# An attention and feed-forward block on eight cores: operands prepared by head group at the start, the feed-forward order changed at the end

## The chip, the cores and the metric

One Trainium2 chip, all 8 cores. Each core works alone on 2 of the 16 batches; nothing is exchanged. The metric is the device time in microseconds (us) of the slowest core, the median of several executions. The engines are TensorE (PE, with its weight loads as PEld), VectorE (DVE), ScalarE (ACT), GpSimd (POOL) and SyncE (SP). Each engine works off its own list of instructions in the order written; semaphores hold it back.

## What is computed

For each batch, x and ctx are 256 x 256. Cut to what matters:

```python
q, k, v = layernorm(x), ctx, ctx                  # 16 heads of 16 columns
scores = einsum('bhqd,bhkd->bhqk', qh, kh) / 4
scores = where(abs(i - j) > 64, -inf, scores)     # a band of 64 to each side
y = softmax(scores) @ vh, heads side by side
x = x + y @ W_proj.T + b_proj
n = layernorm(x)
x = x + (silu(n @ wg.T) * (n @ wu.T)) @ wd.T      # hidden 768, weights int / 127
```

## The kernel before

There are B = 2 batches of 256 rows, so NT = 4 row tiles of 128 (0 and 1 are batch 0, 2 and 3 batch 1), and 16 heads a batch, taken four at a time: G = 8 groups, 0 to 3 of batch 0 and 4 to 7 of batch 1. The order on each engine is written out by hand, and nothing reorders it.

**Operands.** For precision q and k are each split in two float16 numbers, a high part (`qparts[..., 0]`, `kparts[..., 0]` and a copy) made on ScalarE (`q_high`, `k_high`) and a low part, the value less its high part (`q_low`, `k_low`). q comes from `stats`, `variance`, `root` (ScalarE), a reciprocal and `norm` (xn1); k is ctx itself. Batch 1's k low half is made on GpSimd (`k_low(1)`), after the two loads of the gate weights and before `vals` is filled with ones (L255) and with ctx (`values`).

**Attention, by group g.** TensorE turns the parts of the group's heads (`turn_parts(g)`, L585) into PSUM; `stacking(g)` copies them to `stack` (L414 on VectorE; group 1 on ScalarE, L350). `scores(g)` (L606 to L626) gives scores whose only use is their maximum. VectorE takes the maxima, `max_inner(g)` (L425) and `max_outer(g)` (L421); TensorE turns them (`neg_turn(g)`, L652); VectorE copies them (`neg_copy(g)`, L430). `scoresT(g, 0)` and `scoresT(g, 1)` (L678, L682) make the transposed scores less the maxima for two heads each, `exps` (L314) takes them to `probs` on ScalarE, and GpSimd cuts the band out (`mask(g)`, L265; the last group's masks are added on TensorE instead, `masksT`, L661). `sum_heads(g)` (L702) multiplies with `vals`, and `heads_copy(g)` (L318, group 6 on VectorE, L437) takes the result. TensorE's loop step k is: scores(k), sum_heads(k-3), scoresT(k-1, 0), turn_parts(k+2), neg_turn(k), scoresT(k-1, 1). Before the first of these it multiplies the identity with itself 18 times (`warm_up(FILL_START)`, L787, two rows of the trace each), and twice again (`FILL_STEP`) before `neg_turn(0)`.

**After the heads.** `heads_turn` (L721), `divide` (L441, L443), `y_turn`, `yT_copy`, `project` (L741), `residual1` (L449), then the second layernorm (`spread2`, `root2` on GpSimd, L274, `norm2`), `x2_turn` (L563), `x2_high` (L327) and `x2_low` (L466).

**Feed-forward.** 13 units n: six blocks of 128 hidden columns for each batch, the last one in two halves. A unit is `gate_up(n)` (L767, 8 matmuls), `silu(n)` (L334), `hidden(n)` (L474), `hidden_high(n)` (L339), the low part (L288 on GpSimd for batch 0, L480 on VectorE for batch 1) and `down(n)` (L780). Batch 1's first unit is n = 6 and needs x2 of batch 1.

## Time and profile before

| | |
|---|---|
| median of 3 runs | 78.79 us (78.4 to 79.38) |
| the profiled execution | 77.68 us; span of its slowest core (core 4) 76.1 us |
| cores of that execution | 74.5 to 76.1 us |
| busy, core 4 | PE 62.2 us (82%), DVE 46.7, ACT 36.3, POOL 31.3 |
| chain that ended last | PE 59%, DVE 12%, issue 10%, ACT 7%, DMA 6%, POOL 1% |

Rows of a timeline begin with start and duration; the bracket at the end is the idle time of the engine before the row and who ended it. Where equal instructions are merged, xN counts them. Times are from the span's start on that core, core 4 if no other is named. Between the span and the device time of the profiled execution lie 1.6 us.

### The profile page before, as it was taken

Reading aid. Unit: us, or ns where it says so; the run is one execution under the profiler, and the core shown is the slowest. Engines: PE = TensorE matmul, PEld = TensorE weight load, DVE = VectorE, ACT = ScalarE, POOL = GpSimd, SP = SyncE. Lnnn points to the kernel's source line nnn. Section 1 sums busy time; section 2 is a strip of 40 time slices with the busy share of each in tenths; the row PEclk is TensorE's granted clock in tenths of the full one; section 3 lists DMA queues with packets and bytes.
Section 4 is the critical chain, followed back from the end, with each engine's and each line's share of the span. In section 5 each row is a group of like instructions: output and inputs, shape, how many; then the busy total and the mean of one; then the engine's idle time right before and its main releaser. Section 6 shows DMA issues by size and latency. Waiting matters only on the chain.

```text
span 76.1 us, 2669 instructions; the slowest of 8 cores (74.5 to 76.1 us)
## 1 busy us (share of the span) xinstructions
PE 62.2 (82%) x952; PEld 45.5 (60%) x952; DVE 46.7 (61%) x112; ACT 36.3 (48%) x86; POOL 31.3 (41%) x65
## 2 busy tenths in 40 slices
PE   0899549778699999998798799677999959999830
PEld 0899438455456656665564466363788847879510
DVE  0806988886966667666583404866377553287850
ACT  3403918538364656565606465805336372385600
POOL 4800678000969797979090830120014745000000
PEclk9999999999999999999999999999999999999999
DMA  0499198000035152535000000000000000003003
GB/s 0 87 297 316 58 103 110 2 4 9 0 18 94 14 90 24 96 11 101 0 0 9 0 0 0 0 0 9 0 0 0 0 0 4 9 0 138 0 11 127
DMA packets 2316, 3.31 MB, mean 43 GB/s; under 512 B 256, under 2 KB 1664, under 8 KB 2304
## 3 DMA queue, kind: packets, MB, share of 16 engines
q0 software_dynamic: 864, 1.18, 12.1%
q1 hardware_dynamic: 1440, 1.97, 8.3%
q8 instruction: 8, 0.13, 0.8%
q14 instruction: 4, 0.03, 0.1%
HBM read 3.80 MB, written 0.52 MB: 57 GB/s over the span
## 4 chain that ended last, share of the span: by engine, by line
PE 59%; DVE 12%; issue 10%; ACT 7%; DMA 6%; POOL 1%; DVEq 0%; ACTq 0%; POOLq 0%
PE psum L767 13%; PE psum L702 7%; DMA X<-x 6%; PE psum L780 5%; PE psum L741 5%; PE psum L678 5%; PE psum L585 4%; PE psum L721 3%; PE psum L619 3%; PE psum L682 3%; PE psum L625 2%; PE psum L606 2%; PE psum L652 2%; DVE xn L393 1%; DVE mv L389 1%
## 5 line engine op out<-in xcount | busy, mean ns | idle before, releaser
L265 POOL TENSOR_SCALAR_AFFINE_SELECT probs<-probs 128x256 f32<-128x256 f32 (+2 forms) x32 | 14.2, 481 | 12.2 <-ACT probs L314 12.2
L314 ACT ACTIVATE probs<-psum 128x384 f32<-128x384 f32 x32 | 14.0, 488 | 8.4 <-PE psum L682 8.2
L425 DVE TENSOR_REDUCE neg<-psum 128x4 f32<-128x768 f32 x8 | 7.6, 955 | 2.4 <-PE psum L626 2.4
L334 ACT ACTIVATE gs<-psum 128x256 f32<-128x256 f32 (+1 forms) x13 | 4.8, 366 | 8.8 <-PE psum L767 8.5
L787 PE MATMUL psum<-ident 128*128 128x128 f32 x40 | 6.8, 344 | 2.2 <-POOL ident L226 2.2
L474 DVE SCALAR_TENSOR_TENSOR hf<-psum,gs 128x256 f32<-128x256 f32 (+1 forms) x13 | 5.1, 401 | 5.0 <-ACT gs L334 4.9
L288 POOL TENSOR_TENSOR hl<-hf,hh 128x256 f16<-128x256 f32 x6 | 4.0, 671 | 9.4 <-ACT hh L339 8.2
L787 PEld LDWEIGHTS psum<-ident 128*128 128x128 f32 x40 | 6.4, 255 | 2.2 <-issue 2.1
L702 PE MATMUL psum<-probs,vals 128*32 128x192 f32 x128 | 6.7, 330 | 0.4
L780 PE MATMUL psum<-wdT,hh 128*128 128x256 f16 x24 | 5.9, 271 | 1.2 <-POOL hl L288 0.8
L678 PE MATMUL psum<-negT,pick 64*128 64x192 f16 x64 | 5.7, 247 | 1.2 <-DVE negT L430 0.9
L767 PE MATMUL psum<-xh,wgT 128*128 128x256 f16 (+1 forms) x26 | 6.1, 264 | 0.6 <-DVE xl L466 0.6
L318 ACT ACTIVATE heads<-psum 128x256 f32<-128x256 f32 x7 | 2.7, 384 | 7.9 <-PE psum L702 7.7
L414 DVE COPY stack<-psum 128x1024 f16<-128x1024 f16 x7 | 4.8, 690 | 2.5 <-PE psum L585 2.4
L767 PE MATMUL psum<-xl,wgT 128*128 128x256 f16 (+1 forms) x26 | 6.1, 264 | 0.0
L767 PE MATMUL psum<-xl,wuT 128*128 128x256 f16 (+1 forms) x26 | 6.1, 265 | 0.0
L767 PE MATMUL psum<-xh,wuT 128*128 128x256 f16 (+1 forms) x26 | 6.1, 264 | 0.0
L780 PE MATMUL psum<-wdT,hl 128*128 128x256 f16 x24 | 5.9, 272 | 0.0
L339 ACT ACTIVATE hh<-hf 128x256 f16<-128x256 f32 (+1 forms) x13 | 5.1, 396 | 1.5 <-DVE hf L474 1.5
L421 DVE TENSOR_REDUCE neg<-psum 128x4 f32<-128x512 f32 x8 | 5.4, 681 | 0.0
L682 PE MATMUL psum<-stack 64*128 64x192 f16 x64 | 5.4, 243 | 0.0
L678 PEld LDWEIGHTS psum<-negT,pick 64*128 64x128 f16 x64 | 2.1, 94 | 5.0 <-issue 4.9
(93 smaller groups left out, 148.4 us busy)
## 6 DMA issues: line engine op xcount, KB each, us to landing
X<-x SPq DMA_DIRECT2D x2, 256.0 KB, 4.8
ctxs<-ctx SPq DMA_DIRECT2D x2, 256.0 KB, 5.0
out<-yo SPq DMA_DIRECT2D x4, 128.0 KB, 2.0
wgT<-wg POOLq DMA_DIRECT2D x2, 192.0 KB, 4.8
wuT<-wu POOLq DMA_DIRECT2D x2, 192.0 KB, 3.4
wdT<-wd POOLq DMA_DIRECT2D x2, 192.0 KB, 3.8
wpT<-wp SPq DMA_DIRECT2D x1, 256.0 KB, 5.4
bias_all<-bias SPq DMA_DIRECT2D x1, 128.0 KB, 5.2
```

Source lines behind the costliest of these rows:

```text
L265: nc.gpsimd.affine_select(out=p, in_=p, compare_op=ALU.is_ge, fill=0.0, base=base, pattern=[[0, size], [step, n]], channel_multiplier=cm). ...
L314: nc.scalar.activation(probs[:, n], bank_st(n)[:, 0:2 * BAND], ACT.Exp, scale=DH ** -0.5).then_inc(s_P, 1)
L339: nc.scalar.activation(hh[:, b, j, lo:hi], hf[:, n % GU_BUF, lo:hi], ACT.Copy).then_inc(s_hh, 1)
L421: nc.vector.tensor_reduce(max_into(g, 0), bank_outer.rearrange("p (c j k) -> p c j k", c=2, j=2), AX_X, ALU.max, negate=True).then_inc(s_m ...
L425: nc.vector.tensor_reduce(max_into(g, 1), psum[:, INNER:INNER + 2, 0:2 * BAND].rearrange("p c (j k) -> p c j k", j=2), AX_X, ALU.max, nega ...
L474: nc.vector.scalar_tensor_tensor(out=hf[:, n % GU_BUF, lo:hi], in0=bank_gu(n)[:, T + lo:T + hi], scalar=WSCALE * HSCALE, in1=gs[:, n % GU_ ...
L678: mm(bank_st(n + c)[:, q * BAND:(q + 1) * BAND], pick[rows(c), j], negT[rows(c), g % 2, q * WINDOW:q * WINDOW + BAND], start=q == 0 and no ...
L682: last = mm(bank_st(n + c)[:, q * BAND:(q + 1) * BAND], k_of(g, c, j)[:, q * P:(q + 1) * P], q_of(g, c, j)[:, q * WINDOW:q * WINDOW + BAND ...
L702: last = mm(psum[VW * r:VW * (r + 1), bank_sums(g), q * WINDOW:q * WINDOW + BAND], vals[:, b * QT + q, h0 + r, :], probs[:, GROUP * g + r, ...
L767: last = mm(bank_gu(n)[:, half * T + lo:half * T + hi], w[:, u, j * P:(j + 1) * P], part[:, b, u, lo:hi], start=u == 0 and v == 0, stop=u ...
L780: last = mm(bank_down(b * QT + q), part[:, b, j, q * P:(q + 1) * P], wdT[:, j, :], start=j == 0 and v == 0 and (b == 1 or q == 0), stop=j ...
L787: mm(psum[:, SUMS, 0:P], ident[:], ident[:], start=True, stop=True)
```

## The change

At the start: the operands of batch 0 are made in two pieces, first the four heads of group 0 (`FIRST`), then the other twelve (`OTHERS`), on ScalarE and on VectorE, and `stacking(0)` stands between the low halves of the two. Groups 1 and 2 are stacked on ScalarE. Batch 1 is taken out of the start: its k high halves (`k_high1`) are made after the first two exponentials, its statistics after `max_outer(0)`, its root no longer on ScalarE but on GpSimd by a power of -1/2, its q high halves after group 0's exponentials, its q low halves on GpSimd. `norm1` of batch 1 stands after `neg_copy(1)`. In TensorE's list the first run of identity products is 14, two more follow `turn_parts(0)`, one stands before `neg_turn(0)`, and `turn_parts(4)` moves behind `scoresT(1, 1)`. At the end: `sum_heads(5)` goes ahead of the masks, both last `heads_copy` are on ScalarE ahead of its table load, the second `divide` ahead of `x2_low(0)`, `y_turn(3)` and `project(2)` ahead of `gate_up(0)`, `root2(1)` behind the first instead of the second low part, `norm2(1)` one unit earlier, `x2_turn(1)` behind `gate_up(4)`, and every `down(n)` stands behind `gate_up(n + 3)`.

```diff
-FILL_START, FILL_STEP = 18, 2
+FILL_START, FILL_TURN, FILL_STEP = 14, 2, 1
...
-                    pool.wait_ge(s_kh, b + 1)
+                    pool.wait_ge(s_kh1, 1)
...
-                pool.wait_ge(s_ql, QT)
+                pool.wait_ge(s_ql0, 2)
                 k_low(1)
                 nc.gpsimd.memset(vals[:, :, :, DH:VW], 1.0).then_inc(s_ones_v, 1)
+                pool.wait_ge(s_half, 1)
+                pool.wait_ge(s_va1, 1)
+                nc.gpsimd.tensor_tensor(rstd1[:, QT:NT], var1[:], neghalf[:], ALU.pow).then_inc(s_rs1, 1)
                 values(0)
                 values(1)
+                for i in range(QT, NT):
+                    pool.wait_ge(s_qh1, i - QT + 1)
+                    nc.gpsimd.tensor_tensor(qparts[:, i, :, 1], by_head(xn1[:, i]), qparts[:, i, :, 0],
+                                            ALU.subtract).then_inc(s_ql1, 1)
...
-                    if n == 1:
+                    if n == 0:
                         root2(1)
...
+                def k_high1():
+                    act.wait_ge(ld_c[1], 16)
...
-                root(0)
-                k_high(0)
-                q_high(0)
-                q_high(1)
-                k_high(1)
-                root(1)
+                root()
+                k_high0(FIRST)
+                q_high0(FIRST, 0)
+                k_high0(OTHERS)
+                q_high0(OTHERS, 1)
...
+                stacking(1)
+                stacking(2)
                 for g in range(G):
                     if g >= 2:
                         heads_copy(g - 2)
+                    if g == 1:
+                        q_high(2)
+                        q_high(3)
                     exps(g, range(0, 2))
                     if g == 0:
-                        q_high(2)
-                        q_high(3)
+                        k_high1()
                     exps(g, range(2, GROUP))
+                heads_copy(G - 2)
+                heads_copy(G - 1)
...
+                def norm1():
+                    dve.wait_ge(s_rs1, 2)
+                    norm(1, mv1, rstd1, xn1, s_xn1)
...
                 for g in range(1, G):
                     max_inner(g)
                     max_outer(g)
+                    if g in (1, 2):
+                        neg_copy(g)
                     if g == 1:
-                        q_low(2)
-                        q_low(3)
+                        norm1()
                     if g + 2 < G:
                         stacking(g + 2)
...
                     scoresT(k - 1, 0)
-                    if k + 2 < G:
+                    if k + 2 < G and k != 2:
                         turn_parts(k + 2)
...
                     scoresT(k - 1, 1)
+                    if k == 2:
+                        turn_parts(4)
...
+                sum_heads(G - 3)
                 masksT(LAST)
                 masksT(LAST + 1)
-                sum_heads(G - 3)
                 scoresT(G - 1, 0)
+                masksT(LAST + 2)
                 project(0)
-                masksT(LAST + 2)
...
-                gate_up(0)
                 y_turn(3)
                 project(2)
+                gate_up(0)
+                project(3)
                 gate_up(1)
-                project(3)
                 gate_up(2)
                 for n in range(3, HT):
                     gate_up(n)
+                    if n == HT - 2:
+                        x2_turn(1)
                     down(n - 3)
-                x2_turn(1)
-                down(HT - 3)
                 for n in range(HT, NU):
-                    if n < HT + 2:
-                        down(n - 2)
                     gate_up(n)
-                    if n >= HT + 3:
-                        down(n - 3)
+                    down(n - 3)
```

GpSimd's list at the start, before: from the loads of the gate weights to the first mask. `q_low` and `k_high` are the semaphores of those parts, `probs` that of the exponentials.

```order
L243 DMA wgT<-wg 128x768 [waits ctx_loaded1]
L243 DMA wgT<-wg 128x768
L237 TENSOR_TENSOR kparts<-ctxs,kparts 128x32x16 [waits q_low,k_high]
L255 MEMSET vals 128x64x16
L248 COPY vals<-ctxs 128x32x16 [waits ctx_loaded0]
L248 COPY vals<-ctxs 128x32x16 [waits ctx_loaded1]
L265 AFFINE_SELECT probs<-probs 128x4x64 [waits probs]
```

The same place in the changed kernel; here `k_high` is the semaphore that `k_high1` raises, and `var1` the one of batch 1's variance.

```order
L253 DMA wgT<-wg 128x768 [waits ctx_loaded1]
L253 DMA wgT<-wg 128x768
L247 TENSOR_TENSOR kparts<-ctxs,kparts 128x32x16 [waits q0_low,k_high]
L265 MEMSET vals 128x64x16
L268 TENSOR_TENSOR rstd<-var,neghalf 128x2 [waits neghalf_ready,var1]
L258 COPY vals<-ctxs 128x32x16 [waits ctx_loaded0]
L258 COPY vals<-ctxs 128x32x16 [waits ctx_loaded1]
L273 TENSOR_TENSOR qparts<-xn,qparts 128x16x16 [waits q1_high] x2
L282 AFFINE_SELECT probs<-probs 128x4x64 [waits probs]
```

The root and the two q low halves of batch 1 have come in, the root behind batch 1's k low half.

ScalarE's list, before, from the high parts to group 0's exponentials.

```order
L301 ACTIVATE kparts<-ctxs 128x32x2x16 [waits ctx_loaded0]
L309 ACTIVATE qparts<-xn 128x16x16 [waits normed1] x2
L301 ACTIVATE kparts<-ctxs 128x32x2x16 [waits ctx_loaded1]
L305 ACTIVATE std<-mv,eps 128x2 [waits mv1]
L348 ACTIVATE warm<-eps 128x1 [waits table_warmed]
L350 ACTIVATE stack<-psum 128x1024 [waits turned]
L314 ACTIVATE probs<-psum 128x384 [waits scoresT] x2
```

The same place in the changed kernel.

```order
L331 ACTIVATE qparts<-xn 128x2x12x16 [waits normed0]
L377 ACTIVATE warm<-eps 128x1 [waits table_warmed]
L369 ACTIVATE stack<-psum 128x1024 [waits turned] x2
L340 ACTIVATE probs<-psum 128x384 [waits scoresT] x2
L323 ACTIVATE kparts<-ctxs 128x32x2x16 [waits ctx_loaded1]
L340 ACTIVATE probs<-psum 128x384 [waits scoresT] x2
L335 ACTIVATE qparts<-xn 128x16x16 [waits normed1] x2
```

Batch 1's k high half has moved from ahead of the stacking to behind the first two exponentials.

VectorE's list, before, from `max_outer(0)` to `max_inner(2)`.

```order
L421 TENSOR_REDUCE neg<-psum 128x2x2 [waits scores_outer]
L414 COPY stack<-psum 128x1024 [waits turned]
L430 TENSOR_SCALAR negT<-psum 66x256 [waits neg_transposed]
L398 RECIPROCAL rstd<-std 128x2 [waits std1]
L393 TENSOR_SCALAR xn<-X,mv,rstd 128x256 [waits rstd1]
L393 TENSOR_SCALAR xn<-X,mv,rstd 128x256
L425 TENSOR_REDUCE neg<-psum 128x2x2 [waits scores_inner]
L421 TENSOR_REDUCE neg<-psum 128x2x2 [waits scores_outer]
L404 TENSOR_TENSOR qparts<-xn,qparts 128x16x16 [waits q_high] x2
L414 COPY stack<-psum 128x1024 [waits turned]
L430 TENSOR_SCALAR negT<-psum 66x256 [waits neg_transposed]
L425 TENSOR_REDUCE neg<-psum 128x2x2 [waits scores_inner]
```

The changed kernel from the addition that ends batch 1's variance to `max_inner(2)`.

```order
L552 TENSOR_SCALAR var<-mv 128x2 [waits mv1]
L464 TENSOR_REDUCE neg<-psum 128x2x2 [waits scores_inner]
L460 TENSOR_REDUCE neg<-psum 128x2x2 [waits scores_outer]
L469 TENSOR_SCALAR negT<-psum 66x256 [waits neg_transposed]
L423 TENSOR_SCALAR xn<-X,mv,rstd 128x256 [waits rstd1]
L423 TENSOR_SCALAR xn<-X,mv,rstd 128x256
L453 COPY stack<-psum 128x1024 [waits turned]
L464 TENSOR_REDUCE neg<-psum 128x2x2 [waits scores_inner]
```

`norm1` of batch 1, which waits for the second `rstd1`, stands between `neg_copy(1)` and the stacking of group 3, with `max_inner(2)` behind both.

## Rows read from the trace of the kernel before

**Rows 1.** The cores' spans and mean granted TensorE clock, of core 4, the slowest.

```profile
core 4: 76.1 us, clock 1.000
```

**Rows 2.** Core 4's timeline, VectorE, groups 0 to 2.

```profile
10.18 0.69 DVE L414 COPY stack<-psum 128x1024 f16<-128x1024 f16 x1 [0.22 <-PE psum L585]
...
11.81 0.96 DVE L425 TENSOR_REDUCE neg<-psum 128x4 f32<-128x768 f32 x1 [0.33 <-PE psum L626]
...
14.71 0.73 DVE L393 TENSOR_SCALAR xn<-X,mv,rstd 128x256 f32<-128x256 f32 x2
...
15.36 0.95 DVE L425 TENSOR_REDUCE neg<-psum 128x4 f32<-128x768 f32 x1
...
19.35 0.94 DVE L425 TENSOR_REDUCE neg<-psum 128x4 f32<-128x768 f32 x1
...
71.88 0.28 DVE L480 TENSOR_TENSOR hl<-hf,hh 128x128 f16<-128x128 f32 x1
```

**Rows 3.** Core 4's timeline, ScalarE, up to the first exponentials.

```profile
8.73 1.04 ACT L301 ACTIVATE kparts<-ctxs 128x1024 f16<-128x1024 f32 x1
...
11.89 1.28 ACT L348 ACT_TABLE_LOAD   x1
...
13.30 1.00 ACT L350 ACTIVATE stack<-psum 128x1024 f16<-128x1024 f16 x1
...
16.47 0.87 ACT L314 ACTIVATE probs<-psum 128x384 f32<-128x384 f32 x2 [2.16 <-PE psum L682]
```

**Rows 4.** Core 4's timeline, GpSimd: k low half, ones, and root2(0).

```profile
9.92 1.15 POOL L237 TENSOR_TENSOR kparts<-ctxs,kparts 128x512 f16<-128x512 f32 x1 [0.45 <-ACT kparts L301]
...
11.02 0.95 POOL L255 MEMSET vals<- 128x1024 f32 x1
...
49.27 0.71 POOL L274 TENSOR_TENSOR rstd<-var,neghalf 128x2 f32<-128x2 f32 x1 [4.74 <-DVE var L457]
```

**Rows 5.** Core 4's TensorE: scores(3) begins; then all engines, 22.9 to 34 us.

```profile
21.78 0.30 PE L606 MATMUL psum<-masks,ident_b 64*64 64x256 bf16 x4
```

```profile
22.90:34.00 11.10, 10.72 (x264) 6.92 (x264) 7.46 (x13) 6.21 (x15) 9.62 (x18) 1.00 0.40 56
```

**Rows 6.** Core 7 by microsecond: busy PE, PEld, DVE, ACT, POOL, then PEclk.

```profile
15.00:16.00 1.00, 0.60 (x29) 0.43 (x22) 0.46 (x1) 1.00 (x3) 0.00 (x0) 0.91 0.02 8
16.00:17.00 1.00, 1.00 (x21) 0.42 (x13) 0.74 (x3) 0.46 (x2) 0.00 (x0) 0.50 0.00 0
...
19.00:20.00 1.00, 1.00 (x42) 0.80 (x40) 1.00 (x2) 0.33 (x1) 1.00 (x3) 0.88 0.00 0
```

**Rows 7.** TensorE from neg_turn(1) to scores(2)'s last row: core 1, then core 7.

```profile
15.98 0.28 PE L652 MATMUL psum<-ident,neg 128*66 128x128 f32 x1
...
17.49 0.22 PE L620 MATMUL psum<-stack 64*64 64x128 f16 x1
```

```profile
16.28 0.42 PE L652 MATMUL psum<-ident,neg 128*66 128x128 f32 x1
...
18.72 0.31 PE L620 MATMUL psum<-stack 64*64 64x128 f16 x1
```

**Rows 8.** First identity products: core 2's timeline; by microsecond core 2, then core 3.

```profile
2.16 7.18 PE L787 MATMUL psum<-ident 128*128 128x128 f32 x36 [2.16 <-POOL ident L226]
```

```profile
7.00:8.00 1.00, 1.00 (x6) 1.00 0.81 303
```

```profile
5.00:6.00 1.00, 1.00 (x11) 1.00 0.75 164
```

**Rows 9.** Core 4's timeline, TensorE and GpSimd, the waits after 42 us.

```profile
42.85 0.33 PE L661 MATMUL psum<-masks,ident_b 128*128 128x192 bf16 x2 [0.40 <-ACT probs L314]
...
49.84 1.06 PE L721 MATMUL psum<-ident,heads 128*128 128x128 f32 x8 [0.98 <-DVE heads L437]
...
59.11 0.70 POOL L274 TENSOR_TENSOR rstd<-var,neghalf 128x2 f32<-128x2 f32 x1
...
62.71 0.27 PE L780 MATMUL psum<-wdT,hh 128*128 128x256 f16 x1 [0.79 <-POOL hl L288]
```

## What was predicted

> **What bounds the kernel now.** I read the cores first: the slowest ends at 76.1 us, with the clock at full speed [rows 1]. Then the waits and the timeline. From 22.9 to 34 us TensorE is busy 10.72 of 11.1 us [rows 5], so from scores(3) to the last groups the kernel goes at TensorE's pace: whatever delays scores(3), at 21.78 us, delays the end by as much. Before that, the chain runs through VectorE: stacking(0) at 10.18, max_inner(0) at 11.81, max_inner(1) at 15.36, max_inner(2) at 19.35, and 21.78 - 19.35 = 2.43 us from there to scores(3) [rows 2, 5]. From 42 us on TensorE waits again, most at three places, 0.40, 0.98 and 0.79 us [rows 9]. So the change must be priced at two points: when scores(3) starts, and how much of the later waits goes.
>
> **The start, group 0.** The operands of four heads are a quarter of the elements. The nearest row for a small VectorE operation is 0.28 us for 128 elements a row [rows 2], against 0.7 us each for the whole k and q low halves. Walking the list, q's first low piece is done near 8.6 us, the turning near 9.05 and stacking(0) starts near 9.2, where it was 10.18: 1.0 us gained. The pieces for the other heads run beside scores(0). max_inner(0) comes at 10.8, where it was 11.81.
>
> **Groups 1 and 2.** ScalarE's load of the exponential's table (1.28 us [rows 3]) now starts near 9.6 and is over by 11.1, before group 1 is turned (11.45). Two stackings at 1.00 us each follow, 11.5 to 13.4. So scores(1) starts near 12.8, and scoresT(0, 0) at 13.7. On VectorE batch 1's statistics and variance stand ahead of max_inner(1), which then starts at 14.25, 1.1 us earlier than the 15.36 of before. The first two exponentials start at 14.25, where they were at 16.47 [rows 3]. Up to here the change gains 1 to 2 us.
>
> **The new wait.** Behind these exponentials comes a chain through three engines. VectorE is through with neg_copy(1) at about 16.7 and then stands at norm1, which needs the root of batch 1. The root is on GpSimd, behind the ones, behind k_low(1), and k_low(1) waits for k_high1, which ScalarE only reaches after the two exponentials. In numbers: exponentials to 15.1; k_high1 1.04 gives 16.1 [rows 3]; 0.1 to the next engine; k_low(1) 1.1 from start to next start gives 17.3; the ones 0.9 gives 18.2; the root 0.71 and a tenth gives 19.0 [rows 4]. VectorE idles 2.3 us. Queued behind norm1 on VectorE are the stacking of group 3 and max_inner(2): 19.0 + 0.65 for the two norms (14.71 to 15.36, rows 2) + 0.6 for the stacking = 20.25, where it was 19.35. So the gain has turned into a loss of 0.9. On ScalarE the q high halves wait for norm1 as well and hold back group 1's exponentials to 20.2; group 2's maxima are later than that anyway. GpSimd's first mask starts near 21.4 instead of 18.98 and ends near 23.4; sum_heads(0) is not reached before 24.3, so this stays covered, and there are some 0.4 us of slack a group to catch up.
>
> **turn_parts(4)** ran inside the wait for max_outer(2). Now it stands behind scoresT(1, 1), and its 0.55 us come after the wait instead of in it. Then scores(3) starts at 20.25 + 2.43 + 0.55 = 23.2, against 21.78: **1.45 us later**.
>
> **The end.** sum_heads(5) ahead of the masks takes away the 0.40 us of waiting for the exponentials and some switching beside it: 0.5 to 0.7, I take 0.57. Both head copies on ScalarE before the table load let heads_turn(2) start at 49.05 instead of 49.84 (the 0.57 included). The earlier norm2(0) and the second divide ahead of x2_low(0) keep part of it; TensorE still waits half a microsecond for y(3), but gate_up(2), at 56.52 before, comes at 55.6: 0.9 gained so far. The root for batch 1 ran at 59.11 because it stood behind the second low part; behind the first it can start near 57.1, so norm2(1) is done near 58.6, x2_turn(1) runs behind gate_up(4) without a wait, and gate_up(6) finds its operands at 61.0. The 0.79 us wait and some 0.2 beside it go, and down(3) and down(4) fill in behind gate_up. Sum: **1.9 us gained**. The last units' chain, silu, product, high, low, down, is as before. If hidden(2) and hidden(3), which now stand behind norm2(1), came late enough to hold ScalarE up, up to 1.0 of this would be lost.
>
> So without anything else the sum is +1.45 - 1.9 = -0.45 us.
>
> **The clock.** In the new order TensorE runs scoresT(1, 0) until 18.0 and then has nothing until max_outer(2) ends near 21.8: nearly 4 us of idle time, after a stretch from 14.7 that is half idle already. Core 7 shows what much less idle time can do: in the microsecond from 15 its PE was busy 0.60, and the granted clock then fell to 0.50, which is 1.2 of 2.4 GHz. The clock column reads 0.91, three times 0.50 and 0.88 from 15 to 20, so 0.18 + 3 + 0.24 = 3.4 us were at half speed [rows 6]. Between the same two instructions it needed 18.72 - 16.28 = 2.44 us where core 1 needed 17.49 - 15.98 = 1.51 [rows 7]: 0.38 us lost for each microsecond at half speed. The kernel's start shows how long the return can take on a busy engine: the identity products begin at 2.2 us on every core; core 3 runs 11 of them in the microsecond from 5, core 2 still only 6 in that from 7, though the clock column reads 1.00 in both [rows 8]. So full speed came about 3 us after the start on one, and some 6 us after it on the other. So a fall costs 0.38 x 3.4 = 1.3 us at least and 0.38 x 6 = 2.3 at most, and it falls on the stretch that TensorE bounds. The slowest of eight cores counts, so I take the upper part, 1.9.
>
> The Trainium skill (TensorE: Matmul & The Clock Gate, HAM oscillation — how this bites in real kernels) says that waits between bursts of matmuls let the array fall back to the low clock each time. The fall on core 7 agrees. By that rule the time is the +1.4 of the forecast, and without it the -0.45.
>
> **Forecast.** -0.45 + 1.9 = about +1.4 us. The profiled execution would go from 77.68 to 79.1, the median of 78.79 to 80.2. Of the cases this is the likeliest, 50%, with its own range of 79.2 to 81.2: +0.4 to +2.4, by the two ends of the clock's price and half a microsecond in the walk.
>
> **Rivals.** (1) The wait comes, but the clock holds: -0.45, so 78.3. For it: the other cores kept the clock from 15 to 20 us, through gaps of about a microsecond; against it: this gap is four times as long. 17%. (2) The wait is covered: k_high1 or the exponentials come so early that norm1 never waits. Then scores(3) starts 2.2 us sooner, and the sum is -2.7: 76.1. Against it: each link of the chain is an instruction with a row, and only its start could be wrong, by 0.4. 8%. (3) The clock falls in the front too. The first run of products is 8 rows shorter and ends near 7.3, so TensorE is idle for a microsecond before turn_parts(0) and half of the next 1.5; a fall at about 9 would slow scores(0), the turnings and scores(1), 3.4 us at 0.38 = 1.3 more, and this ahead of the chain, so it adds in full: 78.79 + 1.4 + 1.3 = 81.5. It decides from one core on, if that core is late anyway. 25%: slower. That the change does not do what it says has no room, since the lists are fixed.
>
> **How the numbers follow.** A measurement of this kernel can tell about 2%, 1.6 us, from no change: slower begins at 80.4, faster ends at 77.2. The forecast's range lies for two fifths above 80.4, which gives 0.2; with most of rival 3 that makes 0.44 slower. Faster is rival 2 and a little of rival 1: 0.09. The rest, 0.47, is no change. The range must reach rival 1's 78.3 less its half microsecond and rival 3's 81.5 with the same: 77.9 to 82.0.
>
> **What the profile after would show.** stacking(0) near 9.2 and the first exponentials near 14.3, if the start is right. VectorE idle for about 2.3 us before its norm of batch 1, ended by GpSimd's root at about 19, if the wait is right; with no idle time there, the main step is wrong. TensorE idle almost 4 us up to about 21.9, scores(3) at 23.2 or later, and a granted clock of 0.5 on several cores somewhere between 19 and 28 us. At the end no wait ahead of x2_turn(1) and of batch 1's first gate_up, and heads_turn(2) less than 0.5 us behind the last head sum. What would make the forecast wrong: the clock at 1.0 throughout, or the last stretch, from scores(3) to the end, not shorter by 1.9 less what the clock takes.

## The result and the profile after

The changed kernel takes 80.62 us, median of 5 executions (80.58 to 81.2); the kernel before takes 78.9 (78.4 to 79.38, 5 executions). The ratio is 1.032, with a 95% interval from 1.024 to 1.040: slower. The forecast was 80.2, inside 77.9 to 82.0. Ratios, here and below, are of undisturbed executions alone, so they can differ a little from the quotient of the medians.

Two cores of the changed kernel, and the clock row of the page, which is of core 1. They answer to [rows 1]:

```profile
core 1: 79.7 us, clock 0.957
core 4: 77.7 us, clock 0.953
```

```profile
PEclk9999999999955579999999999999999999999999
```

Core 1 is the slowest now, and no core is left at 1.000. In this execution all eight had fallen to half speed somewhere between 15.8 and 29 us; in the other four, of which only the means are on record, no core is above 0.973 either. Before, only core 7 had fallen between 9 and 70 us. Core 1's span is 3.6 us longer than that of core 4 before, while the medians differ by 1.7: the profiled execution of before (77.68) was faster than all five behind its median, and that of after (81.2) was the slowest of its five. So the terms read from the two traces must sum to 3.6, and not to 1.7.

The front, core 1's timeline: VectorE, which answers to [rows 2], then ScalarE, to [rows 3], then GpSimd, to [rows 4]:

```profile
9.03 0.71 DVE L434 TENSOR_SCALAR xn<-X,mv,rstd 128x192 f32<-128x192 f32 x2
9.81 0.69 DVE L453 COPY stack<-psum 128x1024 f16<-128x1024 f16 x1
...
11.45 0.96 DVE L464 TENSOR_REDUCE neg<-psum 128x4 f32<-128x768 f32 x1
...
15.00 0.96 DVE L464 TENSOR_REDUCE neg<-psum 128x4 f32<-128x768 f32 x1
...
20.08 1.23 DVE L423 TENSOR_SCALAR xn<-X,mv,rstd 128x256 f32<-128x256 f32 x2 [2.46 <-POOL rstd L268]
21.23 0.68 DVE L453 COPY stack<-psum 128x1024 f16<-128x1024 f16 x1
21.83 0.94 DVE L464 TENSOR_REDUCE neg<-psum 128x4 f32<-128x768 f32 x1
```

```profile
12.30 1.94 ACT L369 ACTIVATE stack<-psum 128x1024 f16<-128x1024 f16 x2 [0.42 <-PE psum L623]
15.28 0.87 ACT L340 ACTIVATE probs<-psum 128x384 f32<-128x384 f32 x2 [1.05 <-PE psum L719]
16.04 1.06 ACT L323 ACTIVATE kparts<-ctxs 128x1024 f16<-128x1024 f32 x1
```

```profile
17.25 1.16 POOL L247 TENSOR_TENSOR kparts<-ctxs,kparts 128x512 f16<-128x512 f32 x1 [7.03 <-ACT kparts L323]
18.35 0.94 POOL L265 MEMSET vals<- 128x1024 f32 x1
19.26 0.71 POOL L268 TENSOR_TENSOR rstd<-var,neghalf 128x2 f32<-128x2 f32 x1
19.94 1.22 POOL L258 COPY vals<-ctxs 128x512 f32<-128x512 f32 x2
```

Read GpSimd's rows first. The root at 19.26 stands behind the ones and k_low(1), which waited 7.03 us for ScalarE's k_high1; that runs at 16.04, behind the first exponentials. VectorE idles 2.46 us for the root. max_inner(2) starts at 21.83, where it was 19.35.

TensorE at the same place, timeline and then stretches (busy PE, PEld, DVE, ACT, POOL, then PEclk); the last line answers to [rows 5]:

```profile
18.59 0.39 PE L719 MATMUL psum<-stack 64*128 64x192 f16 x4
23.52 0.40 PE L690 MATMUL psum<-ident,neg 128*66 128x128 f32 x1 [4.54 <-DVE neg L460]
...
24.81 0.62 PE L623 MATMUL psum<-ident_h,kparts 128*32 128x128 f16 x16
...
25.79 0.43 PE L644 MATMUL psum<-masks,ident_b 64*64 64x256 bf16 x4
```

```profile
21.00:22.00 1.00, 0.00 (x0) 0.00 (x0) 1.00 (x3) 0.80 (x3) 0.81 (x3) 1.00 0.00 0
22.00:23.00 1.00, 0.00 (x0) 0.00 (x0) 1.00 (x2) 0.58 (x2) 1.00 (x4) 0.55 0.00 0
24.00:25.00 1.00, 1.00 (x18) 0.63 (x21) 0.42 (x1) 0.03 (x1) 1.00 (x3) 0.50 0.00 0
28.00:29.00 1.00, 1.00 (x18) 0.40 (x12) 0.63 (x2) 0.11 (x1) 0.98 (x2) 0.54 0.08 16
22.90:34.00 11.10, 10.39 (x216) 6.55 (x218) 6.12 (x10) 4.26 (x10) 8.41 (x17) 0.73 0.29 40
```

TensorE is empty for 4.54 us. Near 22 us, while it is still idle, the clock falls to 0.50 (1.2 of 2.4 GHz), and stays there until shortly before 29. The stretch of [rows 5] is as busy as before, 10.39 of 11.1, but at a mean clock of 0.73 it gets through 216 matmuls where it was 264. A busy share says nothing of the pace.

Only cores 4 and 7 lost the clock in this way too, inside the long gap. The other five had lost it before the gap, at 15.8 to 18.0 us, at the end of a stop in turn_parts(3), of 1.2 to 2.3 us, or up to 1.7 us behind it. Core 3: the row behind its stop, and the microsecond in which its clock fell while TensorE was busy.

```profile
15.96 0.42 PE L623 MATMUL psum<-ident_h,qparts 128*32 128x128 f16 x12 [1.47 <-issue]
```

```profile
17.00:18.00 1.00, 1.00 (x26) 0.69 (x22) 0.26 (x1) 0.75 (x2) 1.00 (x2) 0.83 0.00 0
```

So the long gap is the cause of the fall on the slowest core and on two more. What the stop is comes further down.

The end, core 1's TensorE, and GpSimd's root2(1). It answers to [rows 9]:

```profile
47.21 0.86 PE L739 MATMUL psum<-probs,vals 128*32 128x192 f32 x16 [0.27 <-POOL probs L282]
...
54.01 1.06 PE L754 MATMUL psum<-ident,heads 128*128 128x128 f32 x8 [0.81 <-ACT heads L344]
...
62.81 0.27 PE L813 MATMUL psum<-wdT,hh 128*128 128x256 f16 x1 [0.30 <-issue]
...
64.26 0.63 PE L601 MATMUL psum<-ident,xn 128*128 128x128 f32 x4
```

```profile
62.32 0.69 POOL L291 TENSOR_TENSOR rstd<-var,neghalf 128x2 f32<-128x2 f32 x1
```

x2_turn(1) has no wait any more, and the 0.79 us on GpSimd's low part is gone. The 0.40 us for the exponentials has become 0.27 us for GpSimd's masks, and heads_turn(2) still waits 0.81 where it was 0.98.

### The profile page after: what moved, and what is told of

The parts are those of the page before. It is cut to its first block, busy times and chain, and to the rows that moved or that the text cites. A ratio compares the mean times of both kernels' runs of the same rounds, so it can differ in the third digit from the quotient of the medians.

```text
span 79.7 us, 2662 instructions; the slowest of 8 cores (77.7 to 79.7 us)
## 1 busy us (share of the span) xinstructions
PE 63.2 (79%) x946; PEld 45.7 (57%) x946; DVE 46.4 (58%) x111; ACT 38.0 (48%) x90; POOL 33.4 (42%) x68
## 4 chain that ended last, share of the span: by engine, by line
PE 58%; DVE 13%; issue 9%; DMA 6%; ACT 5%; POOL 3%; DVEq 1%; ACTq 0%; POOLq 0%
PE psum L800 13%; PE psum L739 7%; DMA X<-x 6%; PE psum L813 6%; PE psum L774 5%; PE psum L623 5%; PE psum L715 4%; PE psum L663 3%; PE psum L657 3%; PE psum L719 2%; PE psum L644 2%; PE psum L690 2%; DVE xn L423 2%; DVE stack L453 2%; PE psum L754 2%
## 5 line engine op out<-in xcount | busy, mean ns | idle before, releaser
L739 PE MATMUL psum<-probs,vals 128*32 128x192 f32 x128 | 7.3, 354 | 0.4 <-POOL probs L282 0.3
L820 PE MATMUL psum<-ident 128*128 128x128 f32 x34 | 5.9, 339 | 2.2 <-POOL ident L236 2.2
L820 PEld LDWEIGHTS psum<-ident 128*128 128x128 f32 x34 | 5.4, 247 | 2.3 <-issue 2.1
L690 PE MATMUL psum<-ident,neg 128*66 128x128 f32 x8 | 2.3, 288 | 5.3 <-DVE neg L460 4.9
L453 DVE COPY stack<-psum 128x1024 f16<-128x1024 f16 x6 | 4.1, 689 | 4.0 <-PE psum L623 4.0
L423 DVE TENSOR_SCALAR xn<-X,mv,rstd 128x256 f32<-128x256 f32 x6 | 3.0, 534 | 4.6 <-POOL rstd L268 2.5
```

Of the source, the lines that this page charges most:

```text
L453: nc.vector.tensor_copy(stack[:, g].rearrange("p s j t -> p (s j t)"), bank_turn(g)).then_inc(s_stack, 1)
L739: last = mm(psum[VW * r:VW * (r + 1), bank_sums(g), q * WINDOW:q * WINDOW + BAND], vals[:, b * QT + q, h0 + r, :], probs[:, GROUP * g + r, ...
L820: mm(psum[:, SUMS, 0:P], ident[:], ident[:], start=True, stop=True)
```

## The experiments

**The end alone.** The kernel before with nothing but the new end:

```diff
-                    if n == 1:
+                    if n == 0:
                         root2(1)
...
+                sum_heads(G - 3)
...
-                sum_heads(G - 3)
...
+                    if n == HT - 2:
+                        x2_turn(1)
```

> The kernel before with only the end of the change: the last groups, the head copies, the second layernorm and the orders of the feed-forward part. Theory: the end alone gains what the changed kernel's profile shows between neg_turn(7) and the last instruction, 33.8 us against 34.9, so about -1.2 us, to 77.7 us beside 78.9. Rival 1, the prediction's own sum for the end: -1.9 us, to 77.0. Rival 2, the end is what makes the changed kernel slow: over 79.5 us.

Measured: 76.71 us (76.45 to 77.36, 4 executions), ratio 0.990 (0.981 to 0.998). Two of its cores that kept the clock:

```profile
core 3: 74.2 us, clock 1.000
core 4: 74.0 us, clock 1.000
```

The six cores at 0.997 or more end at 74.0 to 74.5, 74.3 in the mean; the seven cores of before that kept the clock up to 70 us end at 74.5 to 76.1, 75.4 in the mean. That is 1.1 us, near the theory's 1.2. The time is less clear: the ratio gives 0.8, with an interval from 0.2 to 1.5, and the medians of this comparison (78.57 and 76.71) give 1.9, the rival's figure. The end is a gain by itself; the loss is all in the front.

**The root ahead of k_low(1).** The changed kernel, GpSimd's list:

```diff
-                k_low(1)
                 nc.gpsimd.memset(vals[:, :, :, DH:VW], 1.0).then_inc(s_ones_v, 1)
...
                 nc.gpsimd.tensor_tensor(rstd1[:, QT:NT], var1[:], neghalf[:], ALU.pow).then_inc(s_rs1, 1)
+                k_low(1)
```

> The changed kernel with one reorder on GpSimd: ones and batch 1's root ahead of k_low(1), so that the root no longer waits for k_high1. Theory (the chain k_high1, k_low(1), ones, root holds norm1, and TensorE's gap lets the clock fall): VectorE's 2.5 us wait ahead of norm1 goes, max_inner(2) starts near 19.4 instead of 21.8, TensorE's idle stretch before neg_turn(2) shrinks from 4.5 to about 2 us, the granted clock stays above 0.97 on most cores, and the time is 77.9 to 78.5 us. Rival 1 (the smaller pieces and the shorter first fill make it slow): the wait goes but the time stays above 80. Rival 2 (only the wait counts, the clock not): 79.2 or so, about 1.7 us above the theory's time less what was never lost.

Measured: 79.18 (78.87 to 83.71, 5 executions), ratio 1.022 (1.008 to 1.036). The norm starts at 16.6 to 18.0 us without a wait, and max_inner(2) at 18.3 to 19.5, so the chain through three engines was what held VectorE up. Core 1's VectorE:

```profile
16.77 1.02 DVE L423 TENSOR_SCALAR xn<-X,mv,rstd 128x256 f32<-128x256 f32 x2
```

In time it is 0.8 us by the two ratios (1.032 - 1.022, of 78.6), and the theory's 77.9 to 78.5 was missed. The clock still falls on all eight cores (0.934 to 0.953). On five of them it falls at 15.9 to 18.0 us, in or behind a stop in turn_parts(3) of 1.5 to 2.6 us, and so before the gap that this edit shortens; on the other three it falls up to 1.3 us behind the shorter gap.

**And turn_parts(4) back inside the wait:**

```diff
-                    if k + 2 < G and k != 2:
+                    if k + 2 < G:
                         turn_parts(k + 2)
```

> As the run with the root first, and turn_parts(4) back ahead of neg_turn(2), inside TensorE's wait for max_outer(2). Theory: its 0.55 us come off the path, so 0.4 to 0.6 us less than the run with the root first, near 77.6. Rival: it now waits for the q low halves of batch 1, which GpSimd makes near 20.5, later than max_outer(2) ends, and nothing is gained or up to 0.5 us lost.

Measured: 77.74 (77.03 to 79.08, 11 executions), ratio 0.999 (0.993 to 1.006). That is 1.8 us less than the run above by the ratios (1.4 by the medians), where 0.4 to 0.6 was expected. The cores near a clock of 0.95 gain 0.8 of it (76.6 us in the mean of the executions behind the ratio, now 75.8), and half of the cores of the profiled execution no longer lose the clock. So turn_parts(4) outside the wait cost more than its own time. Its cores show the price of the clock, since one program ran at both levels. First the cores, then max_inner(2) and (3) of core 0, and of core 3:

```profile
core 0: 75.9 us, clock 0.955
core 3: 73.8 us, clock 1.000
```

```profile
17.99 0.94 DVE L464 TENSOR_REDUCE neg<-psum 128x4 f32<-128x768 f32 x1
...
22.29 0.96 DVE L464 TENSOR_REDUCE neg<-psum 128x4 f32<-128x768 f32 x1 [0.84 <-PE psum L664]
```

```profile
18.22 0.94 DVE L464 TENSOR_REDUCE neg<-psum 128x4 f32<-128x768 f32 x1
...
21.45 0.96 DVE L464 TENSOR_REDUCE neg<-psum 128x4 f32<-128x768 f32 x1
```

22.29 - 17.99 = 4.30 us between the maxima of two groups on core 0, 21.45 - 18.22 = 3.23 on core 3. The four cores that kept 0.989 or more end at 73.8 to 74.6, the four at 0.955 at 75.4 to 75.9: a fall costs about 1.5 us a core here. Over the six executions behind the ratio it is less: the cores at 0.987 or more average 74.9, those near 0.95 75.8, so 0.9.

**Sixteen products of the identity in the gap,** the changed kernel otherwise:

```diff
                     if k + 2 < G and k != 2:
                         turn_parts(k + 2)
+                    if k == 2:
+                        warm_up(16)
```

> The changed kernel with 16 identity products ahead of neg_turn(2), about 3.5 us of work in a gap of 4.5; nothing else is changed, so all waits stay. Theory (the fallen clock costs 1.3 to 2.3 us): the mean granted clock of the cores rises from 0.93 to 0.957 to 0.98 or more and the time falls from 80.6 to about 79.0. Rival (the time is lost in the wait alone, and the slow clock lies beside it): 80.4 or more.

Measured: 81.16 (80.76 to 81.42, 4 executions), ratio 1.045 (1.038 to 1.052). The time is no better, rather worse. By core it is another matter; core 3, its products in the timeline, and core 1:

```profile
core 1: 79.2 us, clock 0.957
...
core 3: 76.4 us, clock 1.000
```

```profile
18.01 3.84 PE L820 MATMUL psum<-ident 128*128 128x128 f32 x32
21.87 0.27 PE L690 MATMUL psum<-ident,neg 128*66 128x128 f32 x1
```

Where the clock had held up to 18 us, it now holds throughout, and the core ends at 76.4 to 77.1, not 77.7 to 79.7. On four cores it had fallen before the products began (core 1 shows 0.68 as the mean from 14 to 19 us), and there they ran slowly in the chain's way. The slowest core sets the time, so half a cure is none.

**The norm beside the copies.** GpSimd's copies of the values behind its q low halves:

```diff
-                values(0)
-                values(1)
...
                                             ALU.subtract).then_inc(s_ql1, 1)
+                values(0)
+                values(1)
```

> The changed kernel with the two copies of ctx into vals behind the q low halves on GpSimd, so that nothing runs on GpSimd while VectorE makes batch 1's norms. Theory (the two norms took 1.23 us on all cores because the copies ran beside them, 0.73 alone): 0.73 again, max_inner(2) starts 0.5 us sooner after norm1's start, and the time falls by 0.3 to 0.6 us from 80.6. Rival (small operations behind a semaphore are slow anyway): 1.23 stays and the time too.

Measured: 80.29 (80.22 to 80.44, 4 executions), ratio 1.031 (1.025 to 1.036). Core 1's VectorE:

```profile
19.49 0.73 DVE L423 TENSOR_SCALAR xn<-X,mv,rstd 128x256 f32<-128x256 f32 x2 [2.47 <-POOL rstd L268]
...
20.74 0.95 DVE L464 TENSOR_REDUCE neg<-psum 128x4 f32<-128x768 f32 x1
```

With GpSimd idle beside it, the norm takes 0.73 on every core, where it took 1.23, and max_inner(2) comes 1.25 us behind its start, not 1.75. That is the 0.5 us that the walk had missed. The time hardly moves, from a ratio of 1.032 to 1.031, where 0.3 to 0.6 us was expected. Where the half microsecond went is not shown: GpSimd's first mask comes later (22.92 where it was 22.59), but no matmul near it waits for a mask, and the clock fell on all eight cores again, on five of them in or behind the stop in turn_parts(3).

**The gate's weights later.** On two of the eight cores before and on seven of the changed kernel TensorE stops in the middle of turn_parts(3), near 15 us, for nothing that the profile names; before for 0.40 and 0.95 us, now for 0.37 to 2.29. Core 2 of the changed kernel: the stretch up to the stop, and the row behind it.

```profile
0.00:15.70 15.70, 11.27 (x204) 9.36 (x204) 10.71 (x30) 8.86 (x16) 3.65 (x13) 1.00 0.59 118
```

```profile
16.16 0.53 PE L623 MATMUL psum<-ident_h,qparts 128*32 128x128 f16 x12 [1.74 <-issue]
```

It is behind exactly the 204th matmul of the program in all 49 cases that the traces of eight kernels show, and it is 0.20 to 2.56 us long. A fixed place in the instructions, whatever data they work on, suggests that the instructions themselves come late. They are read over DMA, on queues that the page lists under that name, and the trace times these transfers. Core 2's DMA from 12.00 to 13.78 us, then from 13.78 to 14.76 (queue, packets, MB, share of 16 engines):

```profile
q0 software_dynamic: 206, 0.27, 90.7%
```

```profile
q8 instruction: 1, 0.02, 6.0%
```

One packet of instructions starts at 13.80 us, when the gate's weights (queue 0) have all but landed, and ends at 14.74; TensorE goes on at 16.16, which is 1.4 us later. On each of the seven cores that stop, the stop ends 1.2 to 1.5 us behind the end of such a packet. On core 4, which does not stop, the packet had started at 11.43. So, with the root first and turn_parts(4) in place, GpSimd issues those two loads 5 us later, behind the root:

```diff
-                weights(0, 0)
-                weights(0, 1)
...
                 nc.gpsimd.tensor_tensor(rstd1[:, QT:NT], var1[:], neghalf[:], ALU.pow).then_inc(s_rs1, 1)
+                pool.wait_ge(ld_c[1], 16)
+                weights(0, 0)
+                weights(0, 1)
                 k_low(1)
```

> The run with the root first and turn_parts(4) back, and GpSimd issues the two loads of the gate weights behind batch 1's root instead of at the start, near 14.5 us instead of near 9. What is tested: in all runs so far TensorE stands still behind its 204th matmul, in turn_parts(3), for 0.4 to 2.6 us, with nothing that the profile shows, and goes on at 14.8 to 16.9 us, some 2 us after the traffic of these loads has ended. Theory: it waits for its own instructions, whose transfer is queued with those loads. Then the stop at row 204 goes or falls under 0.5 us, neg_turn(1) follows max_outer(1) at once, and the time is 0.5 to 1.0 us under the run with turn_parts(4) back, near 77.0. Rival: the stop has a fixed moment or another cause, it stays at 1 us or more, and the time is the same or, with the loads beside the masks, up to 0.5 us longer.

Measured: 78.24 (77.83 to 83.11, 12 executions), ratio 1.004 (0.998 to 1.009). Core 2, turn_parts(3) without the stop:

```profile
14.47 0.41 PE L623 MATMUL psum<-ident_h,kparts 128*32 128x128 f16 x16
14.70 0.46 PE L623 MATMUL psum<-ident_h,qparts 128*32 128x128 f16 x16
```

The stop, which all eight cores of the kernel without this edit had (0.91 to 1.74 us), is gone from all eight, so these loads made it. The packet of instructions comes earlier with it: it starts at 11.3 to 12.6 us on the eight cores, where it started at 12.6 to 13.7. Core 2's DMA from 12.18 to 13.14 us:

```profile
q8 instruction: 1, 0.02, 6.1%
```

The time did not improve, where 0.5 to 1.0 us was expected: VectorE now reaches the norm sooner, beside k_low(1) and the values on GpSimd, and it takes 1.63 or 1.64 us on every core; and the clock still fell on five cores, at 19.3 to 20.8 us, with no stop ahead of it.

**All repairs together.** The last kernel, with the values behind the q low halves and three products ahead of neg_turn(1) and of turn_parts(4):

```diff
                     scoresT(k - 1, 0)
+                    if k == 2:
+                        warm_up(3)
                     if k + 2 < G:
                         turn_parts(k + 2)
+                    if k == 1:
+                        warm_up(3)
```

> All repairs on the changed kernel: root ahead of k_low(1), gate weights issued behind the root, vals copied last, turn_parts(4) back, and three identity products each ahead of neg_turn(1) and of turn_parts(4). Theory: no core loses the clock, scores(3) starts a microsecond sooner than in the kernel before, and with the end's gain the time is 75.5 to 76.5 us. Rival: GpSimd's longer list (the loads behind the root, the q low halves) holds turn_parts(4) up, and the time is that of the end alone or above, 76.7 or more.

Measured: 79.13 (78.14 to 79.78, 4 executions), ratio 1.011 (0.998 to 1.025). The clock held on every core of the profiled execution (0.989 to 1.0; 0.978 on one core of another) and the front was early, and yet the cores ended at 74.8 to 78.3. The expected 75.5 to 76.5 us was missed. The loss is new. Core 5: the matmuls up to 28.5 us, half a microsecond of that stretch, and the row behind it.

```profile
0.00:28.50 28.50, 23.26 (x436) 17.90 (x436) 19.48 (x44) 14.84 (x30) 16.41 (x35) 1.00 0.40 77
...
28.00:28.50 0.50, 0.00 (x0) 0.00 (x0) 0.01 (x1) 0.03 (x1) 0.50 (x2) 1.00 0.89 135
```

```profile
28.91 0.44 PE L715 MATMUL psum<-negT,pick 64*128 64x192 f16 x4 [1.38 <-issue]
```

On all eight cores TensorE stands still before this row, 0.55 to 1.38 us, behind exactly the 436th matmul, while a load of the up weights fills the DMA engines (0.89 busy, 135 GB/s). Here too a packet of instructions had come 1.2 to 1.7 us before the stop's end. Those weights are not used before gate_up, after 50 us. In the next kernel GpSimd issues the four loads of up and down weights two groups later:

```diff
-                    if g < 4:
-                        weights(1 + g // 2, g % 2)
+                    if 2 <= g < 6:
+                        weights(1 + (g - 2) // 2, g % 2)
+                    if g < 4:
```

> Edit: the four loads of the up and down weights, which GpSimd issued behind the masks of groups 0 to 3, stand behind those of groups 2 to 5; all else as in e8. In e8 TensorE stopped behind exactly its 436th matmul on every core, for 0.55 to 1.38 us, at 27 to 29 us, while the load of the up weights that GpSimd had issued at 25.9 us was moving (0.89 of the queues' time); on core 5 also behind about row 320 (0.87) and row 552 (1.51). Theory (the program's own instructions come over the same queues as these loads, so a load in flight at the wrong moment stops TensorE): with the loads two groups on, the stop behind row 436 is gone from every core, maxima 3 to 5 start 3.5 to 3.9 us apart in place of 4.2 to 5.5, and the cores end at 73.5 to 75.0 us, the time at 76.3 to 77.5. Rival A (GpSimd's list is what is late: masks back to back from 20.8 to 29.2 us): the stop stays, since the same work is on GpSimd, and the spans stay at 75 to 78 us with a time of 78 to 79.5. Rival B: the stop only moves to a later row (552 or 668), where a later load now moves, and the time stays within 0.5 us of e8's 79.1.

Measured: 77.06 (76.01 to 77.47, 6 executions), ratio 0.983 (0.973 to 0.994). Core 0 passes the same row (27.16) without a wait:

```profile
22.75 0.86 PE L740 MATMUL psum<-probs,vals 128*32 128x192 f32 x16 [0.81 <-POOL probs L282]
...
27.16 0.34 PE L716 MATMUL psum<-negT,pick 64*128 64x192 f16 x4
```

No core stops there any more, and 2 us come back without a single instruction taken away. Seven cores end at 73.7 to 74.8; core 5, whose clock fell (0.977), at 75.5. The packets of instructions near it start at 23.2 to 24.2 us, where they started at 24.4 to 26.7. A stop farther ahead, in the scores of group 3, shows on five cores (0.32 to 1.15 us), in the kernel above on two (0.60 and 0.87). The rival, that GpSimd's longer list made the stop behind row 436, falls: the list is as long as it was. The list costs something all the same: sum_heads(0) waits for its mask in both kernels, 0.81 us in the row above, up to 0.87 elsewhere. And with everything repaired the new front gains nothing over the old one that this measurement can tell: 0.983 (0.973 to 0.994) here, 0.990 (0.981 to 0.998) with the end alone.

**The end and products in TensorE's small gaps,** on the front of before:

```diff
                 turn_parts(0)
+                warm_up(3)
...
+                    if k == 1:
+                        warm_up(1, STS[0])
+                    if k == 2:
+                        pe.wait_ge(s_P, 2)
+                        warm_up(3, STS[1])
                     scoresT(k - 1, 0)
```

> The kernel before with the end of the change, and seven more identity products in TensorE's gaps at the start: three behind turn_parts(0), one ahead of scoresT(0, 0), three ahead of scoresT(1, 0). Theory (the clock falls after stretches with much idle time): no core falls under a mean granted clock of 0.99, where two of eight did in the run with the end alone, and the time is 0.3 to 0.8 us under that run's 76.7. The stop behind the 204th matmul, if it shows, comes 8 rows earlier in turn_parts(3). Rival: the products delay real work by 0.2 to 0.7 us and the clock falls on one or two cores all the same: 77.0 or more.

> The same kernel as e7, run in more rounds beside the two others: both theories expect e7's 76.64 us within 0.4 us and a ratio of 0.975 to 0.985 to the kernel before. If it comes out above 0.99, the seven products gave nothing over the end alone.

Measured: 76.64 (76.17 to 78.4, 4 executions), ratio 0.984 (0.972 to 0.995); again in more rounds 76.75 (76.02 to 77.33, 6 executions), ratio 0.982 (0.972 to 0.992). In the two profiled executions all cores kept the clock (0.997 or more, 0.988 in the second), where two of eight had lost it with the end alone; in five of the other eight executions one or two cores lost it all the same (0.956 to 0.971). Against the end alone (76.71) there is no gain that this measurement can tell.

**The same with the gate's weights behind the values:**

```diff
-                weights(0, 0)
-                weights(0, 1)
...
                 values(0)
                 values(1)
+                weights(0, 0)
+                weights(0, 1)
```

> Edit: e7 (the end alone, with seven products of the identity in TensorE's idle places) with GpSimd's two loads of the gate weights issued behind its copies of the values, at about 13.3 us in place of 8.8. In e7 TensorE still stopped behind row 204 on cores 2, 4 and 6, for 0.20 to 0.47 us. Theory: the stop is gone on all cores, as in e5, and what GpSimd does ahead of its idle time is 1.3 us sooner; but turn_parts(3) has little to wait for behind it, so the time is 76.0 to 76.7 us, at most 0.5 us less than e7's. Rival: the traffic, now at 13.5 to 17.5 us, meets the next block of instructions (row 320, about 21 us, or 436, about 26 us) and stops TensorE there: 77 to 78 us, with an idle of 0.5 us or more labelled issue behind row 320.

Measured: 76.52 (76.16 to 76.8, 6 executions), ratio 0.981 (0.975 to 0.987). The stop behind row 204 is gone from all cores, the clock is 1.0 on all of them, and of the idle time that nothing explains only 0.30 us at sum_heads(0) is left up to 38 us, on six cores. It is the lowest median of all, though within the measurement's reach of the two above. It beats both kernels.

## Why the prediction was right, and where its steps were not

The time, the sign and, on the slowest core, the cause came out: 80.6 for 80.2, slower by the loss in the front and the clock. The forecast was less sure of the sign than its number: it gave 0.47 to no change and 0.44 to slower, and the 80.2 lies below its own bound of 80.4. And the sum of its terms, +1.4, stands against +3.6 between the two traces. That the medians agree so well is in part luck: the terms were 2.2 us too low in sum for this pair of traces, and the pair is wider apart than the medians, since the other executions of before are 0.7 to 1.7 us longer than the profiled one.

**The start** was mis-sized. stacking(0) was put at 9.2 and came at 9.81, max_inner(0) at 11.45 for 10.8, the first exponentials at 15.28 for 14.25. Of that 0.19 is data that landed later (the first statistics are at 5.97 here, at 5.78 on core 4 before). The rest lies in two terms: the two 64-column norms take 0.54, where two of 256 columns take 0.73 (a quarter of the columns is far from a quarter of the time), and the two stackings on ScalarE begin at 12.30, not 11.5.

**The new wait** was right in place, order and size: 4.80 us from the first exponentials to the norm (4.75 predicted), VectorE idle 2.46 (2.3), ended by GpSimd's root.

**The norm behind it** was mis-sized: 0.65 was taken from [rows 2], where GpSimd is idle beside it; here the values are copied at the same time and it took 1.23. The experiment on it returns the half microsecond. In all max_inner(2) was 2.48 us later and not 0.9: 1.03 of the 1.58 missed is the start, 0.05 the chain, 0.50 the norm.

**turn_parts(4)** cannot be read apart from the clock: it ran at half speed and took 0.98 us from its start to that of scores(3) (24.81 to 25.79), and its return inside the wait gave 1.8 us and not 0.55, as it also shortened the idle time. In the sum it stands at the predicted 0.55, and the rest is put down to the clock. From neg_turn(2) to neg_turn(7) the changed kernel needs 45.94 - 23.52 = 22.42 us, before 41.18 - 21.04 = 20.14, so 2.28 more; less the 0.55 that is 1.7 for **the clock**, where 1.9 was predicted. The experiment with both levels gives 0.9 to 1.5 a core. The gap was 4.54 and not 4.0. Rival 3, a fall near 9 us, did not happen. The mechanism holds for cores 1, 4 and 7 alone, which lost the clock in the gap. Cores 0, 2, 3, 5 and 6 fell already at 15.8 to 18.0 us, at or behind the stop at row 204, which no case had. That the slowest core of this execution is one of the three is luck.

**The end** was mis-sized: 1.9 was predicted, and from neg_turn(7) on it is 34.92 - 33.76 = 1.16; the end alone, on the front of before, shows about the same (1.1 us between the cores that kept the clock, and a ratio of 0.990). The removed 0.79 us is gone, as predicted. What fell short: sum_heads(5) waits 0.27 us for the masks in place of the exponentials; heads_turn(2) still waits 0.81 for ScalarE's two head copies and gained 0.59 of 0.79; gate_up(2) gained 0.68 of 0.9; and down(0), which now comes earlier, waits 0.30 of its own.

**Not seen at all**: the stop behind row 204, which in the changed kernel came ahead of the first fall of the clock on five of eight cores. Core 7's 0.60 of busy time in the microsecond from 15 [rows 6], which the prediction used for the price of the clock, contains such a stop of 0.40 us. It was read as a gap of the order of work, and the question what ended it was not asked.

So the sum is 2.48 + 0.55 + 1.73 - 1.16 = 3.6 for the predicted 0.9 + 0.55 + 1.9 - 1.9 = 1.45.

## What to carry to other kernels

When an operation is moved ahead on one engine, walk the chain of those now behind it through every other engine: here a k copy behind two exponentials made a root on a third engine the latest of all. Price the idle time of TensorE twice, once for itself and once for the clock, and count the cores: a cure on four of eight gives nothing. And look at where background loads lie: a load that nobody needs for 20 us can stop an engine that has all its data.

## What the runs showed of the hardware

**Instructions come late behind loads.** TensorE stopped behind the 204th matmul (0.20 to 2.56 us) and in another order behind the 436th (0.55 to 1.38), with the same count on core after core; moving the loads away in time removed either stop on all cores, and nothing else was changed. Other stops, up to 1.51 us, stood behind the 320th or 321st and the 552nd, so these places are some 116 matmuls apart. In the traces a packet of instructions ended 0.8 to 1.7 us before the end of each stop behind the 204th and the 436th, and it started sooner when the loads were moved. That the packet holds TensorE's own instructions is inferred from this. How the loads hold it up is open: they go by queue 0 and the packet by queue 8, so they do not stand in one queue.

**VectorE's norm beside GpSimd.** 0.73 us for two with GpSimd idle, 1.00 to 1.64 beside its copies and subtractions. The Trainium skill (SBUF — State Buffer, Who interferes with whom) says that VectorE and GpSimd share a pair of ports which one of them can hold exclusively; the trace agrees for this instruction, and the price is that of these rows.

**The clock.** In the changed kernel it fell on three cores while TensorE stood idle for more than 4 us, on the five others at or shortly behind a stop of 1.2 to 2.3 us, and came back 3.4 to 10 us later. The Trainium skill (TensorE: Matmul & The Clock Gate, HAM oscillation — how this bites in real kernels) says that waits between bursts of matmuls let the clock fall, and the trace agrees. What the runs add is how short the waits can be: in the kernel before and in that with the end alone three of sixteen cores fell before 70 us, each in or behind a stop of 0.40 to 0.67 us at row 204, while another went through one of 0.95 at full speed.
